# Attention bias in two float32r parts, folded head scales, and row normalisation on GpSimd

**Profiler page.** How to read it: one execution, slowest core, us unless ns; L and a number is a source line. 1 busy time by engine, 2 the same in 40 slices (tenths; PEclk the granted TensorE clock), 3 DMA queues, 4 the chain that set the end, 5 groups by cost and what they waited for, 6 DMA issues and landing times. The chain is left out here.

```text
span 1070.3 us, 30721 instructions
## 1 busy us (share of the span) xinstructions
PE 818.5 (76%) x9969; PEld 601.6 (56%) x9969; DVE 740.5 (69%) x2255; ACT 496.5 (46%) x1719; POOL 550.9 (51%) x951
## 2 busy tenths in 40 slices
PE   3999999999766877289999999999711577768580
PEld 2777777777535545157777677767501255556370
DVE  4899999999855442158888888888777553636224
ACT  3777777777511111057666766677500122303120
POOL 3665444343225543477766776676100555666643
PEclk9999999999969787589999999999955588989795
DMA  5122111211132231133333332332100215555566
GB/s 156 59 81 69 67 66 70 77 71 65 56 98 78 61 92 45 55 114 105 124 93 121 124 121 98 113 124 92 55 5 22 65 44 144 146 134 153 143 166 197
DMA packets 98743, 100.83 MB, mean 94 GB/s; under 512 B 24510, under 2 KB 76076, under 8 KB 98658
## 3 DMA queue, kind: packets, MB, share of 16 engines
q1 hardware_dynamic: 88306, 88.25, 26.6%
q0 software_dynamic: 6656, 9.66, 3.1%
q10 hardware_dynamic: 3696, 1.84, 0.6%
HBM read 60.84 MB, written 44.17 MB: 98 GB/s over the span
## 5 line engine op out<-in xcount | busy, mean ns | idle before, releaser
L546 ACT ACTIVATE P<-bank,mx 128x120 f32<-128x120 f32 x1024 | 276.5, 426 | 40.8 <-DVE mx L810 40.7
L451 PE MATMUL bank<-ident,P 128*120 128x128 f32 x1024 | 165.3, 284 | 33.6 <-ACT P L546 32.0
L810 DVE TENSOR_REDUCE mx<-bank 128x4 f32<-128x480 f32 x256 | 149.7, 646 | 7.8 <-PE bank L438 5.5
L451 PEld LDWEIGHTS bank<-ident,P 128*120 128x120 f32 x1024 | 106.9, 137 | 77.8 <-ACT P L546 43.5
L610 POOL TENSOR_SCALAR rs<-mv 128x1 f32<-128x1 f32 x128 | 28.6, 223 | 168.6 <-DVE mv L792 168.5
L1637 POOL DMA_INDIRECT expert_sums<-y,sum_rows x64 | 76.2, 1190 | 59.6 <-DVE y L1701 33.7
L467 PE MATMUL bank<-PT,Vb 120*32 120x128 f32 x2048 | 105.9, 279 | 0.0
L467 PE MATMUL bank<-PT,headcols 120*32 120x128 f32 x2048 | 102.8, 273 | 0.0
L637 POOL TENSOR_TENSOR Qm<-qf,qmask 128x512 f32<-128x512 f32 x64 | 66.6, 1041 | 65.5 <-ACT qf L530 63.8
L428 PE MATMUL bank<-bp,identb 128*128 128x480 bf16 x384 | 100.2, 372 | 0.0
L1627 POOL DMA_INDIRECT xg<-token_rows,tokens x64 | 61.3, 958 | 74.7 <-DVE tokens L1681 56.1
(11 more groups left out here) (239 smaller groups left out, 1810.5 us busy)
## 6 DMA issues: line engine op xcount, KB each, us to landing
expert_sums<-zeros SPq DMA_DIRECT2D x32, 512.0 KB, 3.4
choice_rows<-zeros SPq DMA_DIRECT2D x32, 384.0 KB, 2.4
yrows<-choice_rows SPq DMA_DIRECT2D x32, 384.0 KB, 3.1
XT<-expert_sums SPq DMA_DIRECT2D x16, 512.0 KB
XS<-expert_sums SPq DMA_DIRECT2D x16, 512.0 KB
w<-in_w13T SPq DMA_DIRECT2D x8, 704.0 KB, 4.0
token_rows<-payload SPq DMA_DIRECT2D x32, 128.0 KB, 1.7
ctx<-in_ctxT SPq DMA_DIRECT2D x64, 60.0 KB, 1.8
```

The costliest lines, as they stand in the source:

```text
L451: mm = nc.tensor.transpose(TB[r % 2][0:KV, S * j:S * j + S], t.P[:, r, j, :], t.ident[:])
L546: e = nc.scalar.activation(t.P[:, r, j, :], heads(SC[r])[:, j, :], ACT.Exp, bias=t.mx[:, G * r + j:G * r + j + 1], scale=-1.0)
L810: ve.tensor_reduce(t.mx[:, G * r:G * r + G], heads(SC[r]), AX.X, ALU.min).then_inc(ev.mins, 1)
```

**Old kernel.**

| | before |
|---|---|
| time, median of 3 (lowest to highest) | 1070.8 us (1068.65 to 1071.6) |
| profiled execution: time, span | 1072.03 us, 1070.3 us |
| PE busy (TensorE) | 818.5 us, 76% |
| DVE busy (VectorE) | 740.5 us, 69% |
| ACT busy (ScalarE) | 496.5 us, 46% |
| POOL busy (GpSimd) | 550.9 us, 51% |
| mean granted TensorE clock | 0.888 |

**Computes.**

```python
def _L0_xattn_ref(q, k, v, mask, w_q, w_k, w_v, w_o):
    ...
    scores = jnp.where(mask, scores, NEG)
    ...
def _L1_xattn_ref(query, key, value, attention_bias, in_proj_weight, in_proj_bias, out_w, out_b, head_scales, key_padding_mask):
    ...
    v = (value @ vw.T + vb).reshape(B, Tk, H, hd).transpose(0, 2, 1, 3)
    scores = jnp.einsum('bhqd,bhkd->bhqk', q, k) * scaling
    scores = scores + attention_bias[:, None, :, :]
    scores = jnp.where(key_padding_mask[:, None, None, :], -jnp.inf, scores)
    attn = jax.nn.softmax(scores, axis=-1)
    out = jnp.einsum('bhqk,bhkd->bhqd', attn, v)
    out = out * head_scales[None, :, None, None]
    out = out.transpose(0, 2, 1, 3).reshape(B, Tq, D)
    return out @ out_w.T + out_b
...
x = x + jnp.tanh(g_xattn[0]) * _L0_xattn_ref(_layernorm(x, axis=-1), ctx_1024, ctx_1024, mask_1x1xSxS2_bk0, ...)
x = x + jnp.tanh(g_ffn[0]) * _L0_ffn_ref(_layernorm(x, axis=-1), ...)
x = x + jnp.tanh(g_xattn[1]) * _L1_xattn_ref(_layernorm(x, axis=-1), ctx_1024, ctx_1024, fside_BxSxS2_0, ...)
x = x + jnp.tanh(g_ffn[1]) * _L1_ffn_ref(_layernorm(x, axis=-1), ...)
```

**Change tried.** The bias is split into two float32r parts where there were three bfloat16 parts, and is added by a float32r identity. The head scales of layer 1 are multiplied into the rows of its output weights once, and its value bias is carried through these weights into the output bias by one matmul at batch 6 of layer 0; `normalise` keeps only its division. GpSimd subtracts the mean and multiplies by the reciprocal deviation, in two operations, for `norm1` in layer 0 and for `norm2` in both layers (`norm1` of layer 1 stays on VectorE). GpSimd also scales the router's shares in layer 0. The first context load is issued in the set-up, the start of layer 1's pipeline is ordered anew, and in the list building of layer 0 two picks go ahead of a wait. The diff, cut to its core:

```diff
 def setup_block(nc, t, d, sem, ps):
+            sp.dma_start(t.ctx[:, 0, :], d.ctxT[0]).then_inc(t.ctx_loaded, 16)
...
             def biases(b, u, r):
-                parts = [t.mask0[:]] if L == 0 else [t.bp[:, u, x, :] for x in range(3)]
+                parts = [t.mask0[:]] if L == 0 else [t.bp[:, u, x, :] for x in range(2)]
                 for x, part in enumerate(parts):
-                    nc.tensor.matmul(heads(SC[r]), t.identb[:], part.unsqueeze(1).broadcast_to([S, G, KV]),
+                    nc.tensor.matmul(heads(SC[r]), t.identb[:] if L == 0 else t.identr[:], part.unsqueeze(1).broadcast_to([S, G, KV]),
                                      start=(x == 0), stop=False)
...
             def project_out(b, u):
                 pe.wait_ge(ev.out, b + 1)
+                if L == 0 and isinstance(b, int) and b == BIAS_AT:
+                    pe.wait_ge(t.constants, t.consts_made + t.value_bias_made)
+                    nc.tensor.matmul(bias_ps, t.wq_in[1][:], t.woT[1][:], start=True, stop=True)
...
             def router_exp(b, u):
                 used(act, ev.payload, b - 1)
+                if L == 0:
+                    used(act, ev.shares, b - 1)
...
-            def rstd(b, u, k, stats, ready, stepsem):
+            def rstd(b, u, k, stats, stepsem, v=None):
...
-                power.then_inc(ready, 1)
+                if L == 1 and k == 0:
+                    power.then_inc(ev.rstd1, 1)
+                    c.end()
+                    return
+                c.then(power)
+                if k == 0:
+                    Apart.wait(pool, ev.xT, b - 1)
+                    normed, made = t.xn[:, u, :], ev.xn
+                else:
+                    Apart.wait(pool, ev.rows_stored, 16 * (b - 3))
+                    normed, made = t.payload[:, v, 0:D], ev.xn2
+                c.then(nc.gpsimd.tensor_tensor(normed, at(t.X, b), t.mv[:, k, u, 0:1].broadcast_to([128, D]), ALU.subtract))
+                nc.gpsimd.tensor_tensor(normed, normed, t.rstd[:, k, u, :].broadcast_to([128, D]), ALU.mult).then_inc(made, 1)
                 c.end()
 
             def split_bias(m, u):
...
                 c.then(nc.gpsimd.tensor_copy(t.bp[:, u, 0, :], t.fb2[:, 0, :]))
-                c.then(nc.gpsimd.tensor_tensor(t.fb2[:, 1, :], t.fb2[:, 0, :], t.bp[:, u, 0, :], ALU.subtract),
-                       apart=True)
-                c.then(nc.gpsimd.tensor_copy(t.bp[:, u, 1, :], t.fb2[:, 1, :]))
-                nc.gpsimd.tensor_tensor(t.bp[:, u, 2, :], t.fb2[:, 1, :], t.bp[:, u, 1, :],
+                nc.gpsimd.tensor_tensor(t.bp[:, u, 1, :], t.fb2[:, 0, :], t.bp[:, u, 0, :],
                                         ALU.subtract).then_inc(ev.bias_parts, 1)
...
-            def keep_choice(p, u):
+            def keep_choice(p, u, v):
 
                 pool.wait_ge(ev.sel, p + 1)
+                nc.gpsimd.tensor_tensor(t.payload[:, v, D:D + E0], t.ex[:, u, :],
+                                        t.exrec[:, u, :].broadcast_to([128, E0]), ALU.mult).then_inc(ev.shares, 1)
...
             def second_weights():
+                const.note(nc.gpsimd.tensor_copy(t.identr[:], t.ident[:]))
+                const.then(nc.gpsimd.tensor_tensor(t.woT[1][:], t.woT[1][:], t.hs[:].broadcast_to([128, D]), ALU.mult))
+                const.note(nc.gpsimd.tensor_copy(t.wq_in[1][:], t.qkvb[:, 2:3].broadcast_to([128, 128])))
...
             def normalise(p, u, c):
                 scaled = ve.tensor_tensor(t.oT[:, u, :], pv_ps, t.rsum[:], ALU.mult)
-                if L == 1:
-                    c.then(scaled)
-                    scaled = ve.tensor_scalar(t.oT[:, u, :], t.oT[:, u, :], t.qkvb[:, 2:3], t.hs[:],
-                                              ALU.add, ALU.mult)
                 scaled.then_inc(ev.out, 1)
 
             def residual(p, u):
                 if L == 1:
                     dve.wait_ge(ev.outb, p + 1)
+                elif isinstance(p, int) and p == BIAS_AT:
+                    dve.wait_ge(t.constants, t.consts_made + t.out_bias_made)
+                    ve.scalar_tensor_tensor(t.outbg[:], bias_ps, t.gate[:, 2:3], t.outbg[:], ALU.mult, ALU.add)
...
-            def norm2(p, u, v):
-                dve.wait_ge(ev.stats2, p + 1)
-                dve.wait_ge(ev.rstd2, p + 1)
-                used(dve, ev.rows_stored, 16 * (p - 3))
-                ve.tensor_scalar(t.payload[:, v, 0:D], at(t.X, p), t.mv[:, 1, u, 0:1], t.rstd[:, 1, u, :],
-                                 ALU.subtract, ALU.mult).then_inc(ev.xn2, 1)
...
             def biased0(p, u, v, c):
                 c.settle()
-                c.note(ve.tensor_scalar(t.payload[:, v, D:D + E0], t.ex[:, u, :], t.exrec[:], None, ALU.mult))
-                c.note(ve.scalar_tensor_tensor(t.biased[:], t.ex[:, u, :], t.exrec[:], t.gb[:], ALU.mult, ALU.add))
+                c.note(ve.scalar_tensor_tensor(t.biased[:], t.ex[:, u, :], t.exrec[:, u, :], t.gb[:], ALU.mult, ALU.add))
...
-                if s0 is not None:
+                if L == 1 and s0 is not None and not (isinstance(i, int) and i == 0):
                     norm1(on(i, 3), w, s0)
...
 def experts0_block(nc, t, d, sem, ps):
             hidden(0, 0)
+            picks(0)
+            picks(1)
             pe.wait_ge(l_cumb, 1)
             hidden(0, 1)
-            picks(0)
-            picks(1)
...
-            t.fb2 = tile(ex0, "fb2", [2, KV], F32)
-            t.bp = tile(ex0, "bp", [2, 3, KV], BF16)
+            t.fb2 = tile(ex0, "fb2", [1, KV], F32)
+            t.bp = tile(ex0, "bp", [2, 2, KV], F32R)
```

More of the change, by code:

```diff
@@ L15 @@
 BF16 = mybir.dt.bfloat16
+F32R = mybir.dt.float32r
 U32 = mybir.dt.uint32
@@ L38 @@
 LOOP_FROM, LOOP_TO = 8, 28
+BIAS_AT = 6
 PAY0 = D + 2 * E0
@@ L169, in setup_block @@
     loaded, gates = (sem(x) for x in ("weights_loaded", "gates_ready"))
+    t.ctx_loaded = sem("ctx_loaded_0")
     consts = t.constants = sem("constants_step")
@@ L227, in _ @@
             t.consts_made = c.k
+            t.value_bias_made, t.out_bias_made = 5, 11
         @block.scalar
@@ L269, in attention_block @@
     ev = Named()
-    ev.ctx_loaded = sem("ctx_loaded")
+    ev.ctx_loaded = t.ctx_loaded if L == 0 else sem("ctx_loaded")
     ev.rows_stored = sem("rows_stored")
     ev.stats1 = sem("stats1")
-    ev.rstd1 = sem("rstd1")
     ev.xn = sem("xn")
@@ L296, in attention_block @@
     ev.stats2 = sem("stats2")
-    ev.rstd2 = sem("rstd2")
     ev.xn2 = sem("xn2")
@@ L308, in attention_block @@
     if L == 0:
+        ev.shares = sem("shares")
         ev.xkept = sem("xkept")
@@ L313, in attention_block @@
     else:
+        ev.rstd1 = sem("rstd1")
         ev.bias_loaded = sem("bias_loaded")
@@ L329, in attention_block @@
     pv_ps, sum_ps, o_ps = PV[:, 0:S], PV[:, S:2 * S], PV[:, 2 * S:2 * S + D]
+    bias_ps = PV[:, 3 * S:3 * S + D]
     attn_gate = t.gate[:, 2 * L:2 * L + 1]
@@ L368, in store_rows @@
                 if L == 0:
+                    Apart.wait(sp, ev.shares, b + 1)
                     used(sp, ev.rows_stored, 16 * b)
@@ L379, in step @@
                 if on(i, 3) is not None:
-                    load(on(i, 3), (k + 1) % 2)
+                    if L == 1 or not isinstance(i, int) or on(i, 3) >= 1:
+                        load(on(i, 3), (k + 1) % 2)
                     if L == 1:
@@ L604, in _ @@
         def _(pool):
-            def rstd(b, u, k, stats, ready, stepsem):
+            def rstd(b, u, k, stats, stepsem, v=None):
                 Apart.wait(pool, stats, b + 1)
                 queries0 = L == 0 and k == 0
-                c = Steps(pool, stepsem, 2 if queries0 else 1, b, base(2 if k == 0 else 1))
+                c = Steps(pool, stepsem, 4 if queries0 else 1 if k == 0 else 3, b, base(4 if k == 0 else 3))
                 c.then(nc.gpsimd.tensor_scalar(t.rs[:, k, u, :], t.mv[:, k, u, 1:2], EPS, None, ALU.add))
@@ L621, in split_bias @@
                 Apart.wait(pool, ev.scores, G * (m - 1))
-                c = Steps(pool, ev.p0, 4, m)
+                c = Steps(pool, ev.p0, 2, m)
                 c.then(nc.gpsimd.tensor_tensor(t.fb2[:, 0, :], at(t.padfar_rows, m), t.fb[:, u, :], ALU.subtract),
@@ L680, in second_weights @@
                 const.note(nc.gpsimd.tensor_copy(grouped(t.wkT[1][:]), by_group(t.wk_in[1][:])))
+                const.note(nc.gpsimd.tensor_copy(t.identr[:], t.ident[:]))
+                const.then(nc.gpsimd.tensor_tensor(t.woT[1][:], t.woT[1][:], t.hs[:].broadcast_to([128, D]), ALU.mult))
+                const.note(nc.gpsimd.tensor_copy(t.wq_in[1][:], t.qkvb[:, 2:3].broadcast_to([128, 128])))
+                assert const.k == t.consts_made + t.value_bias_made
                 const.then(nc.gpsimd.tensor_scalar(t.kept[:], t.padT_u8[:], -1.0, 1.0, ALU.mult, ALU.add))
@@ L685, in gated_bias @@
                                                    ALU.mult))
+                assert const.k == t.consts_made + t.out_bias_made
             def padding(q):
@@ L740, in for_later, with start_step @@
                     clear_fetched(1)
```

(49 more changed lines are left out.)

**Forecast.** TensorE was taken to pace the second attention, and TensorE and VectorE to be level in the first. Savings of 26, 11 and 1 us make 38 us, less 3 us for GpSimd queueing: 1036 us, range 1010 to 1066 us.

**After the run.** Run time went down by 3.4%.

The changed kernel takes 1033.66 us, the median of ten runs (1032.45 to 1038.38), against 1070.1 us before in ten runs beside it (1067.71 to 1076.58). The ratio is 0.9663, with a 95% interval from 0.9638 to 0.9687: 36 us less. The profiled execution took 1031.75 us, with a span of 1030.0 us and a mean granted TensorE clock of 0.89 (0.888 before).

What follows compares the result with a forecast made beforehand.

Steps and rivals of the forecast that it cites:

- second attention: Second attention: 0.9 us a batch less over 32 batches is 29 us; with fill and drain 26 us.
- queueing on GpSimd: GpSimd: four more passes, 1.8 us, were said to fit, yet 3 us of the gain were taken off for queueing.
- The third bias part: Second attention, TensorE: four of twelve bias matmuls a batch go, 0.8 us less, taken as 0.7 us for longer weight loads.
- The folded scales: Second attention, before the output projection: VectorE loses 888 ns, TensorE most of a 0.35 us wait; counted 0.2 us a batch.
- TensorE sets the pace: Second attention: TensorE was taken to set the pace, busy 104.25 of 110 us against 94.69 of VectorE.
- The normalisations and shares on GpSimd: First attention: VectorE loses two normalisations of 0.34 us and the share scaling; counted 0.35 us x 32, 11 us.
- The forecast's own bound: First attention: TensorE, at 92%, binds next, so the period can fall by at most 0.5 us.
- The earlier context load and the reordered picks: Context load and picks: issuing the load earlier and reordering the picks were together worth about 1 us.
- a float32r column of two cycles: Second attention, rival: eight matmuls of about 0.4 us replace twelve of 0.26 us, giving 1080 us; chance of slower 0.10.

**Why the prediction was right, and where its mechanism was not.**

The forecast was 1036 us, and 1033.66 us were measured. The main cause of the gain is that the bias of the second attention has one part less. That alone took the kernel before to 0.9768 of its time, 25 us of the 36. And most of that did not come from TensorE. With only GpSimd's splitting of the bias shortened by two passes, and TensorE's matmuls left as they were, the time fell by 1.47%, 16 us; with only the matmuls made fewer, by 0.54%, 6 us.

The forecast's terms were 26 us for the second attention, 11 us for the first, 1 us for reorderings, and 3 us taken off for queueing on GpSimd. The length of an attention is read below from the first to the last division of VectorE, which makes one a batch.

- **The second attention came out as forecast, 25.9 us, on other grounds.** One edit laid on the other, it fell by 13.9 us with GpSimd's split shorter, by 6.0 us more with TensorE's matmuls fewer, and by 7.5 us more with the scales folded; the rest of the change lengthened it by 1.5 us.
- **The third bias part was put at 0.7 us a batch, 22 us, all of it TensorE time.** The size was nearly right (25 us in the whole time, 19.9 us in the attention) and the mechanism was not. By the traces TensorE is held 0.61 us by a bank with three bfloat16 parts and 0.52 us by one with two float32r parts: 0.36 us a batch, 12 us. The forecast took 0.2 us for each matmul less, and 0.1 us a batch for the heavier weight load. But a float32r matmul has a mean of 422 ns against 366, and that took away more than half of the saving. What made up for it was not in the forecast at all. GpSimd forms the bias parts just ahead of its 1.04 us pass for the masked queries, and in the kernel before that pass lay on VectorE's scale-and-bias pass over SBUF, which then took 0.99 us in place of 0.34. VectorE comes late to the row minima, the exponentials come late, and TensorE waits up to 0.81 us for them in a step. With GpSimd 0.7 us earlier the stall is gone: the scale pass and the one behind it fell from 1.31 to 0.70 us together, and TensorE's matmuls waited 2.4 us for exponentials in 200 us where they had waited 8.4 us.
- **The folded scales were counted as 0.2 us a batch, 6 us, for a wait of TensorE before the output projection.** Alone they brought 7 us, 0.19 us a batch, and that wait is gone. But the wait was mostly another effect of the stall: it is 7.1 us in 200 us before, 1.2 us with two parts alone, and none with only GpSimd's split shorter. On top of two parts, where little of it was left, the folding still took 0.32 us from a batch and 7.5 us from the attention. In a batch that is nearly the whole 0.34 us of VectorE's pass, as if that pass itself lay in the ring. Alone, with the stall in place, it freed less, as the stall passed to the next operation of VectorE, the addition of the experts' sum, which rose from 419 to 873 ns.
- **"TensorE sets the pace" in the second attention** was half true. It was the busiest engine, but the period was a ring through TensorE, ScalarE and VectorE, and a stall in any of the three lengthened it. TensorE came near to pacing alone where the stall was gone: busy 197.24 of 200 us in the kernel before with a shorter split, 198.88 of 200 us in the kernel after with three bfloat16 parts. In the kernel after itself it is 194.02 us, as the stall is back in part.
- **The normalisations and shares on GpSimd were counted as 0.35 us a batch in the first attention, 11 us.** It is 4.7 us shorter, and its last division comes 4.7 us earlier. With two bias parts and the folded scales but without the moved normalisations the first attention ended as before (last division at 285.6 us), so these 5 us are theirs. Over 16 batches in mid-loop the period fell from 8.42 to 8.18 us. The forecast's own bound was loose: TensorE was busy 110.24 of 120 us, which leaves 0.68 us of a batch and not 0.5 us. The timelines of VectorE show where the rest of the step's 0.92 us of removed work went. Before:

```profile
166.34 0.15 DVE L860 RECIPROCAL exrec<-exsum 128x1 f32<-128x1 f32 x1
166.41 0.33 DVE L850 TENSOR_SCALAR payload<-X,mv,rstd 128x128 f32 x1
166.65 0.25 DVE L864 TENSOR_SCALAR payload<-ex,exrec 128x64 f32<-128x64 f32 x1
166.82 0.28 DVE L865 SCALAR_TENSOR_TENSOR biased<-ex,exrec,gb 128x64 f32<-128x64 f32 x1
167.01 0.34 DVE L839 SCALAR_TENSOR_TENSOR X<-bank,gate,X 128x128 f32 x1
...
167.61 0.29 DVE L791 BATCH_NORM_STATS2 st<-X 128x6 f32 x1
```

And after:

```profile
164.81 0.15 DVE L890 RECIPROCAL exrec<-exsum 128x1 f32<-128x1 f32 x1
164.99 0.28 DVE L894 SCALAR_TENSOR_TENSOR biased<-ex,exrec,gb 128x64 f32<-128x64 f32 x1
165.19 0.35 DVE L874 SCALAR_TENSOR_TENSOR X<-bank,gate,X 128x128 f32 x1
...
165.99 0.29 DVE L827 BATCH_NORM_STATS2 st<-X 128x6 f32 x1 [0.19 <-issue]
```

- Operations of VectorE that follow each other overlap. The second normalisation and the shares, 0.58 us by their own lengths, moved the next start by only 0.30 us (0.48 to 0.18 us from the reciprocal on). And the statistics of the next normalisation start 0.80 us after the addition of the attention's output where they started 0.60 us after it: 0.20 us are lost again, under "issue", just where the change lets them wait on two more semaphores. That these waits are the cause was argued from the trace and not tried. That a longer queue on GpSimd holds the first attention back, the rival explanation, was not tried; GpSimd still waits there for VectorE's statistics and for the queries (16.1 and 15.1 us in 160 us), so its queue is not always full.
- **The second normalisation on GpSimd in the second attention** was given nothing of its own and brought nothing: the attention is 264.0 us without it and 265.5 us with it. These 1.5 us, which the start of the pipeline in its new order may share in, are what was found of the 3 us for queueing.
- **The earlier context load and the reordered picks were given 1 us.** None of it shows. The first division of the first attention starts at 32.2 us before and after. The stage between the attentions is 3.9 us shorter, 180.6 to 176.7 us, which is less than its spread among the kernels that keep the old order (178.1 to 187.7 us).
- **The rival, a float32r column of two cycles, 1080 us**, needed about 0.4 us for each matmul. Two float32r matmuls hold TensorE 0.52 us, 0.26 us each, against 0.20 us each for three bfloat16 ones, and with only the matmuls made fewer the kernel became faster.
- The whole came right partly by luck. In the second attention a term that was missing (the stall, 13.9 us) stood in for what TensorE's share lacked (6.0 us more when its matmuls are made fewer, where 22 us were counted). In the first attention 5 us came of the 11. Of the 36 us the two attentions give 31; the other 5 or 6 lie in stages whose length varies by more than that from kernel to kernel, and they are not explained.

**What to carry to other kernels.**

Before work on GpSimd is called free because it is off the critical path, look at which VectorE operation lies beside it: compare the mean of that operation with its shortest instance, and where it is two or three times as long, read both engines' timelines side by side. Such a stall is removed by shifting or shortening the GpSimd work, not by deleting the VectorE pass that suffers, since the next pass over SBUF takes its place. The order of the edits matters: taking that pass away brought 0.19 us a batch while the stall stood, and 0.32 us once it was gone. And where stages that an edit does not touch vary by several microseconds, read a small saving from the stage that it does touch, over many batches: four batches of the kernel after gave a period of 8.65 us, sixteen gave 8.81 us.

**What the runs showed of the hardware.**

- A VectorE pass on 128x128 float32 in SBUF took 0.34 us alone and up to 1.24 us (`tensor_scalar`, with fewer matmuls alone) or 1.23 us (a `scalar_tensor_tensor` with two inputs in SBUF, in the kernel after) beside GpSimd's pass for the masked queries (1.04 to 1.14 us); where it took over 0.9 us it ended 0.07 to 0.16 us after that pass. The division of VectorE, which reads PSUM, took 0.95 to 0.96 us in all eight kernels, beside such a pass or not.
- Which engine is held depends on a few hundredths of a microsecond. In the kernel after, VectorE once starts 0.06 us ahead of GpSimd's pass, takes 0.35 us, and GpSimd's takes 1.19 us; four batches later it starts 0.04 us ahead, takes 1.22 us, and GpSimd's takes 1.04 us.

```profile
565.84 0.35 DVE L833 SCALAR_TENSOR_TENSOR X<-ysum,gate,X 128x128 f32 x1
565.90 1.19 POOL L659 TENSOR_TENSOR Qm<-qf,qmask 128x512 f32<-128x512 f32 x1
...
600.43 1.22 DVE L833 SCALAR_TENSOR_TENSOR X<-ysum,gate,X 128x128 f32 x1
600.47 1.04 POOL L659 TENSOR_TENSOR Qm<-qf,qmask 128x512 f32<-128x512 f32 x1
```

- In the kernel after the stall is back in part, here beside GpSimd's last pass of the split as well as beside the masked queries: the addition of the experts' sum has a mean of 677 ns from 480 to 680 us (419 ns before).

```profile
L833 DVE SCALAR_TENSOR_TENSOR X<-ysum,gate,X 128x128 f32 (+1 forms) x22 | 14.9, 677 | 0.1
```

- A float32r matmul of 480 columns leaves one record of 422 ns on average (bfloat16 366 ns), and its weight load takes 191 ns (bfloat16 98 ns).
- GpSimd took 402 ns for a 128x128 float32 `tensor_tensor` with one operand broadcast from a column, and 454 to 462 ns with two full operands.
